# A recurrent stage's returned states and prepared inputs are moved to other steps of a turn

## The edit

The four returns of the turn before, done after the units (0,1), (1,0), (1,1) and (2,0) on TensorE, come after (0,1), (2,0), (4,0) and (7,0); VectorE's additions come after its work for (1,0), (2,0), (4,0) and (7,0). The splitting of the next turn's states moves from k = 3, where each lane's copy and subtraction followed that lane's unit, to k = 8 and 9: lane 0's copy follows unit (8,0) and its subtraction unit (8,1), lane 1's copy (9,0) and its subtraction (9,1). TensorE's waits follow: f gates of (3,0), (3,1), (5,0) and (8,1) wait for the additions of the four returns, and the two later returns wait for ScalarE to have read the f gate of steps 3 and 6. No arithmetic is added or left out.

```diff
-    PREPARE = 3
+    AFTER = {(0, 1): (0, 0), (2, 0): (0, 1), (4, 0): (1, 0), (7, 0): (1, 1)}
+    ADDED = {(1, 0): (0, 0), (2, 0): (0, 1), (4, 0): (1, 0), (7, 0): (1, 1)}
+    READER = {(3, l): (0, l) for l in range(LLANES)} | {(5, 0): (1, 0), (8, 1): (1, 1)}
...
                 for q in gates:
-                    if k == PREPARE and q == GATE["f"] and i:
-
-                        p.wait_ge(res, part_of(i - 1, 1, l))
+                    if (k, l) in READER and q == GATE["f"] and i:
+
+                        p.wait_ge(res, part_of(i - 1, *READER[k, l]))
...
                 if half:
                     p.wait_ge(res, part_of(i, 0, l))
+                    if i < LTURNS - 1:
+                        p.wait_ge(acts_ready, num(i + 1, 3 if l == 0 else 6, l))
...
-                for u, (k, l) in enumerate(UNITS):
-                    of_window(i, k, l)
-                    if i and u:
-                        half, lane = UNITS[u - 1]
-                        returned(i - 1, half, lane)
-                for k in range(2, K):
+                for k in range(K):
                     for l in range(LLANES):
                         of_window(i, k, l)
-                        if i and k == 2 and l == 0:
-                            returned(i - 1, 1, 1)
+                        if i and (k, l) in AFTER:
+                            returned(i - 1, *AFTER[k, l])
...
-                        if k == PREPARE and i < LTURNS - 1:
-                            upper(i + 1, l)
+                        if l == 0 and k in (8, 9) and i < LTURNS - 1:
+                            upper(i + 1, k - 8)
...
                     outer(i, k, l, (lambda: cell(i, *UNITS[u + 1])) if u + 1 < len(UNITS) else None)
-                    if i and u:
-                        half, lane = UNITS[u - 1]
-                        returned(i - 1, half, lane)
+                    if i and (k, l) in ADDED:
+                        returned(i - 1, *ADDED[k, l])
...
                         outer(i, k, l)
-                        if i and k == 2 and l == 0:
-                            returned(i - 1, 1, 1)
-                        if k == PREPARE and i < LTURNS - 1:
-                            lower(i + 1, l)
+                        if i and (k, l) in ADDED:
+                            returned(i - 1, *ADDED[k, l])
+                        if l == 1 and k in (8, 9) and i < LTURNS - 1:
+                            lower(i + 1, k - 8)
```

More of the change, by code:

```diff
@@ L1538, in lstms @@
     UNITS = [(k, l) for k in range(2) for l in range(LLANES)]
-    assert plan[PREPARE][:2] == (2, 1) and LTURNS % 2 == 0
+    assert all(plan[k][1] == 0 for k, _ in AFTER) and all(plan[k][1] == 1 for k, _ in READER)
     def view(t, skip, s, w1, nw):
```

## What the kernel has to compute

```python
def _lstm_last(Wih, Whh, bih, bhh, xs):      # xs [N, p, H]
    def step(carry, x_t):
        h, c = carry
        g = x_t @ Wih.T + h @ Whh.T + bias
        i, f, gg, o = jnp.split(g, 4, axis=-1)
        c = jax.nn.sigmoid(f) * c + jax.nn.sigmoid(i) * jnp.tanh(gg)
        h = jax.nn.sigmoid(o) * jnp.tanh(c)
...
for p in range(1, MAX_SKIP + 1):
    nw = Tv // p
    wins = h[:, :nw * p, :].reshape(Bv * nw, p, Hd)
    last = _lstm_last(Wih[p - 1], Whh[p - 1], bih[p - 1], bhh[p - 1], wins)
    idx = jnp.arange(nw) * p + (p - 1)
    h = h.at[:, idx, :].set(last.reshape(Bv, nw, Hd))
return h
...
x = x + _L3_gnn_ref(...)
```

## The kernel as it stood

| | |
|---|---|
| time, median of 3 runs | 2308.68 us (2308.61 to 2313.93) |
| the profiled execution: time; span | 2307.04 us; 2305.3 us |
| busy in the span: TensorE, weight loads, VectorE, ScalarE | 1837.3 us (80%), 1428.0 us (62%), 1742.1 us (76%), 1208.3 us (52%) |
| granted TensorE clock, mean over the span | 0.813 of full speed |
| 1940 to 2010 us (LSTM stage): TensorE, VectorE, ScalarE busy | 67.18, 53.69, 44.26 of 70.00 us; granted clock 0.97 |

### One profiled run, no edit

One profiled execution on the slowest core, in us unless ns is written; L12 is line 12 of the kernel. 1 busy time (PEld: TensorE's weight loads), 2 busy tenths in 40 slices (PEclk: granted clock), 3 DMA queues, 4 the chain that ended last, 5 costly groups with the idle time before them and its releaser, 6 DMA issues. The chain is left out here.

```text
span 2305.3 us, 35751 instructions
## 1 busy us (share of the span) xinstructions
PE 1837.3 (80%) x9135; PEld 1428.0 (62%) x9135; DVE 1742.1 (76%) x7369; ACT 1208.3 (52%) x2947; POOL 116.7 (5%) x335
## 2 busy tenths in 40 slices
PE   3688899888439960499936999999589998999998
PEld 3566676666314320355625777777478887898887
DVE  5899999999889888766756655665377777777776
ACT  0255555555226760377623555555366666666665
POOL 0001110110000000000002111110000000000000
PEclk6555555555559985699978999999789999999998
DMA  4100000000000000000000000000201001101100
GB/s 125 42 1 0 0 0 0 0 0 0 1 1 1 1 1 0 1 2 3 3 11 10 19 27 18 18 18 27 83 1 37 10 28 37 37 1 37 37 19 19
DMA packets 29404, 38.99 MB, mean 17 GB/s; under 512 B 2749, under 2 KB 21886, under 8 KB 28030
## 3 DMA queue, kind: packets, MB, share of 16 engines
q1 hardware_dynamic: 29310, 37.88, 5.0%
HBM read 20.57 MB, written 17.30 MB: 16 GB/s over the span
## 5 line engine op out<-in xcount | busy, mean ns | idle before, releaser
L1646 ACT ACTIVATE ls_g<-ls_gates,ls_lbias 128x256 f32<-128x256 f32 (+2 forms) x624 | 304.0, 563 | 111.9 <-PE ls_gates L1608 57.5
L1575 PE MATMUL ls_gates<-ls_Xhi,ls_Wih_hi 128*128 128x256 f32 (+2 forms) x624 | 215.7, 357 | 65.0 <-DVE ls_Xhi L1745 45.8
L1575 PE MATMUL ls_gates<-ls_Xhi,ls_Wih_lo 128*128 128x256 f32 (+2 forms) x624 | 211.9, 352 | 0.0
L1575 PEld LDWEIGHTS ls_gates<-ls_Xhi,ls_Wih_hi 128*128 128x128 f32 x624 | 128.3, 206 | 78.8 <-DVE ls_Xhi L1745 50.2
L644 ACT ACTIVATE eig_mu<-eig_pS,tiny 128x1 f32<-128x1 f32 x126 | 32.9, 261 | 245.2 <-PE eig_pS L714 240.4
L1575 PE MATMUL ls_gates<-ls_Xlo,ls_Wih_hi 128*128 128x256 f32 (+2 forms) x624 | 142.9, 347 | 0.2
L721 PE MATMUL eig_pP<-IAQ,eig_u 128*128 128x128 f32 x252 | 95.7, 480 | 49.3 <-DVE eig_u L492 47.4
L1397 ACT ACTIVATE g_lane<-g_B 128x512 f32<-128x512 f32 x128 | 74.3, 593 | 115.7 <-PE g_B L1472 64.0
L1575 PEld LDWEIGHTS ls_gates<-ls_Xhi,ls_Wih_lo 128*128 128x128 f32 x624 | 128.3, 206 | 8.6
L1692 ACT ACTIVATE ls_g<-ls_c 128x512 f32<-128x512 f32 (+2 forms) x144 | 70.2, 487 | 115.7 <-DVEq L1731 115.7
L686 PE MATMUL eig_pD<-big,L_W 128*128 (+1 forms) x256 | 123.9, 586 | 2.5 <-ACT eig_pD L612 2.4
(11 more groups left out here) (467 smaller groups left out, 5039.7 us busy)
## 6 DMA issues: line engine op xcount, KB each, us to landing
rest<-x SPq DMA_DIRECT2D x16, 512.0 KB, 2.6
ls_xr<-rest SPq DMA_DIRECT2D x8, 1024.0 KB, 4.8
out<-ls_xr SPq DMA_DIRECT2D x16, 512.0 KB, 3.2
raw_Wih<-in_Wih SPq DMA_DIRECT2D x1, 1024.0 KB, 4.9
raw_Whh<-in_Whh SPq DMA_DIRECT2D x1, 1024.0 KB, 6.8
scratch<-g_lane SPq DMA_DIRECT2D x32, 16.0 KB
g_lane<-scratch SPq DMA_DIRECT2D x1, 512.0 KB, 3.8
L_W<-in_L_W SPq DMA_DIRECT2D x2, 128.0 KB
```

Of the source, the lines that this page charges most:

```text
L1575: return nc.tensor.matmul(G[l][:, q, 0:n].rearrange("p (w b) -> p w b", b=LB), Wx[w][:, w0 + q * P:w0 + (q + 1) * P], view(X(i, l, part), ...
L1646: return nc.scalar.activation(g[l][GATE[q]][:, 0:n], G[l][:, GATE[q], 0:n], ACT.Tanh if q == "g" else ACT.Sigmoid, bias=bias[:, (skip - 1) ...
```

## Measured

Slower: a run takes 1.1% more time than it did.

| | before | changed |
|---|---|---|
| time, median (lowest to highest) | 2311.3 us (2308.61 to 2314.99) | 2336.24 us (2333.86 to 2337.66) |
| ratio to before, 95% interval | | 1.0106 (1.0086 to 1.0126) |
| span of the profiled execution | 2305.3 us | 2335.0 us |
| granted TensorE clock, mean over the span | 0.813 | 0.828 |

The change makes the kernel 1.1% slower. Of the 29.7 us between the two profiled spans, 6.0 us arise ahead of the LSTM stage (VectorE's first cell starts at 1669.3 and at 1675.3 us), where nothing was changed; the medians differ by 24.9 us and the LSTM stages by 23.7 us.

A forecast was written before the change was run, and what follows sets the result against it. The prediction took VectorE, not TensorE, to set the pace in the p = 4 stretch. Savings of 17 + 2 us against 29 us gave -10 us, slower: 2318 us, range 2298 to 2329.

The forecast's parts named there:

- the main cause: Steps for p = 4, paced by VectorE: one addition, two subtractions and two ScalarE copies added, 4.1 us a turn, 29 us.
- a term that had been left without a number: Unit (5,0): its f gate waits for an addition after VectorE's unit (4,0), which may eat what the filled wait leaves; unsized.
- the gain at 0.3 us a turn: Step 3, TensorE the slower engine: removing the subtractions returns only about 0.3 us a turn, 2 us in the sum.
- 2.5 us a turn, 17 us: Two returns moved from the first steps into TensorE's waits: at most 3.5 us a turn, 2.5 us estimated as kept.
- The wait that was to hold the gain down: Unit (2,0): without the returns it soon waits for VectorE's new states of (1,0); part of lowering 3.5 to 2.5 us.
- The sum: Whole change over seven turns: 17 + 2 - 29 = -10 us, slower.
- the addition there: One VectorE addition of 0.68 us a turn, put into the p = 4 stretch where VectorE sets the pace.
- the 29 us forecast: p = 4 stretch: the added VectorE work and ScalarE copies, 4.1 us a turn, over seven turns.
- The strongest way to the other side: p = 4 steps: VectorE's extra work covered by waits elsewhere, both returns saved whole, 24 us, 2285 us; faster by over 0.3%: 0.2.

## Looking back

### Why the change is slower, and where the prediction failed

The forecast was 10 us slower, near 2318 us; the kernel came out 24.9 us slower, at 2336.24 us. The direction and the main cause were forecast rightly; a term that had been left without a number was the larger part of the error.

**The main cause is the preparation of the next turn's states in steps 8 and 9, the steps for windows of 4.** There VectorE sets the pace: a unit takes 2.89 us, in which it idles only the 0.54 us of the tanh. A subtraction makes a unit 1.2 us longer, and a ScalarE copy ahead of the gates makes one 0.6 us longer. Over seven preparations steps 8 and 9 take 23.8 us more. With the preparation alone moved the kernel took 2339.45 us, 1.2% above before, while the whole change costs 1.1%. The prediction had this right: it put the two subtractions and two copies at 3.4 us a turn, and 3.4 us a turn was measured. The Trainium skill (PSUM — Partial Sum Buffer, Engine vs sequencer instructions) says that the queues of VectorE and ScalarE are strictly first in, first out; the trace agrees, as the next unit's first product starts 1.14 us after a subtraction of 1.22 us, at its end but for 0.08 us. The Trainium skill (VectorE: DVE Perf Modes, The TRN2 errata) gives (N + 151) / 0.96 ns for an fp32 tensor_tensor addition of N columns; an estimate by that formula for 1024 columns is 1.22 us, and the trace agrees, with 1.22 us for this subtraction.

**What the subtractions leave in step 3 is not won where TensorE sets the pace.** The prediction put the gain at 0.3 us a turn, 2 us in all, and with the preparation alone moved it was 1.0 us: step 3 got 9.9 us shorter and step 4 8.9 us longer, since VectorE came earlier and waited for the gates that TensorE's matmuls lead to, 1.79 us ahead of unit (5,0) in one turn where it had been 0.38 us.

**The first steps gave what was predicted, but the clock took part of it back.** Without two of the returns steps 0 and 1 are 16.8 us shorter over the turns; 2.5 us a turn, 17 us, was the estimate for moving them. The wait that was to hold the gain down came: TensorE stands 2.46 us ahead of unit (2,0) in each of seven turns. But step 2 got 4.1 us longer: 5.0 us in three turns whose granted clock was 0.83 or 0.84 where it had been 1.00, less 1.0 us in the other four. The sum had no term for the clock. All four kernels measured with the returns in the new places have two or three such turns in step 2, the two with the old places none; which effect of the new places brings them, no run separates.

Step 7 got 4.4 us longer, near the 4.8 us (0.68 us a turn) that the prediction had for the addition there, in part by luck. In turns at a clock of 1.00 the step takes 4.79 us instead of 4.25 us, so the addition costs 0.54 us a turn, 3.8 us; the rest is the lower clock, in three turns instead of two.

**The step that failed is the wait of unit (5,0), which the prediction named and gave no number.** It said that the f gate of that unit waits for an addition behind VectorE's unit (4,0), "which may eat what the filled wait leaves there", and left it out of the sum of -10 us. In one turn the addition started at 1953.05 us, although its return was done by 1948.2 us, since it came last in VectorE's order for (4,0); TensorE stood still for 0.77 us there, and for 5.4 us over all turns. The cost was larger than the wait: in three of the seven turns the granted clock over (4,1) and (5,0) was 0.62 to 0.64, where it was 0.78 in the other four and 0.75 or 0.76 before. Steps 3 and 4 together, which the sum had 2 us shorter, came out 8.1 us longer. With that one addition put ahead of (4,0) they came out 1.9 us shorter, so the wrong term is worth 10.0 us: 5.4 us of waits, and 4.6 us that go with the lower clock of three turns.

The kernel with that addition earlier took 2317.48 us, 18.8 us less than the change as made. That this is the predicted 2318 us is partly luck: 5.5 us of the gain are lower-clock turns gone from steps 2 and 7, which the edit doesn't touch, and 3.2 us lie ahead of the LSTM stage. By steps, the sum missed the LSTM stage by 13.7 us (10 forecast, 23.7 measured): 10 us in steps 3 and 4, 4 us in steps 0 to 2, while steps 7 to 9 cost 28.2 us of the 29 us forecast. The rest of the miss in the time lies outside the stage and in the median of before, which a fourth run raised by 2.6 us.

**The parts don't add up.** Preparation alone costs 1.2%, the new places of the returns alone, with the preparation left in step 3, 0.5% (2321.43 us), both together 1.1%. When the subtractions leave step 3, VectorE reaches the late addition earlier; with them in place TensorE waited 11.8 us for it instead of 5.4 us. So in these runs the time that step 3 saves is worth something only beside the late addition.

**The idea of the returns was sound.** With the new places of the returns, the preparation left in step 3 by a third set of state tiles, and the addition ahead of (4,0), the kernel took 2300.23 us, 0.9945 (0.9927 to 0.9962) of before. The strongest way to the other side, 2285 us by covering VectorE's extra work and saving both returns whole, did not come: VectorE's work in steps 8 and 9 was covered by nothing and cost 23.8 us.

### What to carry to other kernels

Before moving work into an idle stretch of one engine, list what the other engines do with its result and which of them sets the pace at the new place: here TensorE's waits were filled, while the work that had to move along went to the steps where VectorE has no slack. A wait that a move creates gets a number from the order of the queue that serves it, not a "may": find the instruction that releases it, and see what stands ahead of it. Where a result is needed soon, put the small operation that makes it ahead of the next unit, not behind it. And where a step that nobody touched changes its time, compare its granted clock turn by turn before giving it another cause.

### What the runs showed of the hardware

A short wait can go with a loss above its length, but not in every turn. In the changed kernel TensorE waits 1.16 us and, some 4.4 us later, 0.62 to 1.03 us in each of seven turns. In four of them units (4,1) and (5,0) took 7.66 us at a granted clock of 0.78; in three they took 9.0 to 9.4 us at 0.62 to 0.64. With the second wait gone the same matmuls took 6.7 to 7.2 us at 0.75 or 0.76 in all seven. Steps 2 and 7 moved by several microseconds between kernels whose code is the same there, and unit (2,0) to (2,1) took 4.0 us in some turns and 5.3 to 5.4 us in others of one execution, the latter in the turns with a clock of 0.83 or 0.84 over step 2. What decides where the stretches at 1.2 GHz fall, no run here tells apart.
